# Second-layer expert folding in a gated cross-attention model: fourteen raw-weight slots, and routing's last products one fold from the end

## The chip, the cores and the metric

The kernel runs on one core of one Trainium2 chip. The metric is the device time of one execution in microseconds. TensorE (PE) does matrix products and transposes, ScalarE (ACT) and VectorE (DVE) move results from PSUM to SBUF and do elementwise work, GpSimd (POOL) issues gathers, and SyncE (SP) issues nearly all other transfers. A transfer raises a semaphore by 16 when it has landed.

## What is computed

Two layers over 1024 tokens of width 256, each a gated cross-attention and a gated mixture of experts. The change lies in the second layer's mixture: 32 experts, each with low-rank weight pairs, of which a token uses four.

```python
logits = xf @ gate_w.T
scores = jax.nn.softmax(logits, axis=-1)
tw, ti = jax.lax.top_k(scores, K)                 # K = 4 of E = 32
tw = tw / (tw.sum(-1, keepdims=True) + 1e-20)
rg, ru = xf @ Rg.T, xf @ Ru.T
def expert_fn(Ug_e, Cg_e, Uu_e, Cu_e, Ud_e, Cd_e, w_e, rg, ru):
    g = silu(rg @ Ug_e.T @ Cg_e.T)
    u = ru @ Uu_e.T @ Cu_e.T
    rd = (g * u) @ Rd.T
    return w_e[:, None] * (rd @ Ud_e.T @ Cd_e.T)
y = sum of expert_fn over the experts
x = x + tanh(g_ffn[1]) * (y + shared expert)
```

## The kernel before, in words

The program runs attention and mixture of the first layer, then attention and mixture of the second, on five engines with instruction streams written out by hand. Each engine works strictly in the order written; semaphores tie the engines together. There is no planner: the order of the code is the order of the work.

The second mixture (`f1` in each engine's part) has four stages.

*Folding and routing's input.* The pairs of each expert are multiplied into one matrix: `fold(e, slot, loads)` on PE (L1675) takes the raw weights of expert e out of `rawx[:, slot]`, 496 KB, and makes three products, two of 176 columns into bank `b4` or `b5` by turns and one of 256 columns into `b6`. ACT copies `b6` (L832) and then `b4` or `b5` (L833) into `Wf`, which holds all 32 folded experts. The product into `b6` waits until ACT has emptied `b6` of the expert before (`fold_down`). The first eight folds stand between the work on the eight token tiles: transposes (L1684) and the products that give logits and rows (L1690). The other 24 follow one on another; ahead of expert 15 (`RANK_AT`) PE does `ranks(L1)`, ahead of expert 27 (`TOKENS_AT`) `rows_tokens(L1)`.

*Routing.* From the logits DVE works out which experts each token takes and each row's slot, and builds the one-hot tiles `tile_hot` (L1009) and `row_hot` (L1013). POOL multiplies `tile_hot` by token numbers (L567). `rows_tokens` then makes the products with `te_col` (L1393) and of `tile_hot` with `row_hot` (L1398), from which DVE takes the list of tokens `token_of` (L1020) and the table of experts `te` (L1021).

*The pair loop.* Tokens sorted by expert are worked in 40 tiles, two at a time. For each tile POOL gathers 128 rows out of `row_table` into `rin` (L663); the gathers wait for `token_of`, and only four are out at a time. For each pair PE transposes two tiles of `rin` (stage X, L1713), ACT copies them to `rT` (L866), PE makes gate and up products (stage G, L1724) from `Wf` and from copies in `wG` (DVE) and `wX` (DMA from `Wf`, L535). Stages H (L1731), R (L1736) and Y (L1746) follow; results go out to `sorted_y` (L548). Stage X of a pair waits for the first tile's gather, transposes it, waits for the second's, and transposes that. The first X comes behind the last fold in PE's order, the first G behind the first X.

*The end.* POOL gathers each token's four results (L673), 32 gathers one after another, while the shared expert is worked out and everything is added to `X` and stored.

The raw weights are loaded by SP. Eight slots (`NRAW`) are filled while the second attention runs (L512); load e after that waits until fold e − 8 is done (L516). `row_table` is written (L525) between loads 25 and 26 (`TABLE_AT` is 2 within the last eight), after a wait for all `rows` copies. `rawx` lies where buffers of the first layer lay; `wG` and `wX` share its space.

Of the kernel before, what the change touches and what calls it, by code (L numbers as in the profile page):

```python
# [27 lines left out]
P = 128  # L28
SEQ, C, CKV = 64, 256, 64
# [9 lines left out]
FB = 88  # L39
# [12 lines left out]
E1, K1, I1, SI1, R1 = 32, 4, 176, 352, 128  # L52
# [6 lines left out]
PUNROLL = 4  # L59
SKEW = 4  # L60
PSKEW = 4
TABLE_AT = 2
ROUTE_TURNS = {13: 6, 14: 12}
TAIL0 = 3
KBD_DVE = 1
KG = 4
RANK_AT = 15
TOKENS_AT = 27
LN_CUTS = ((3, T), (T - 2, T), (1, 2, 4, T), (T - 1, T))
NRAW = 8  # L70

CO_ID, CO_MASK, CO_HM, CO_TRI, CO_ONE, CO_COS, CO_SIN, CO_IOTA, CO_TOK = 0, 128, 192, 200, 328, 456, 472, 488, 616
# [12 lines left out]
def col(t, n, width=None, off=0):  # L86

    return bass.ds(t * n + off, n if width is None else width)
# [64 lines left out]
def build(nc, a, out):  # L153
# [4 lines left out]
    with ctx:  # L158
        def sb(name, shape, dt=F32, stack=ctx, side="left"):
            return stack.enter_context(nc.sbuf_tensor(name, shape, dt, side=side))  # L160

        def sem(name):
            return ctx.enter_context(nc.semaphore(name))

        NIN, NOUT, NGOT = 4, 4, 4
# [105 lines left out]
        late = ExitStack()  # L271
        wG = sb("wG", [P, 4, 2, 2 * I1], stack=late)
        wX = sb("wX", [P, 8, WF], stack=late)
        late.close()
        rawx = sb("rawx", [P, NRAW, WEXP])
        wsh = sb("wsh_sb", [P, WSH])
# [15 lines left out]
        V1 = sb("V1", [P, T * 2 * NH * VW], stack=v1)  # L292
        v1.close()
        rows = sb("rows", [P, T * C])
        srT = sb("srT", [P, 2, C])
        red = sb("red", [P, 6, T])
        v8 = sb("v8", [P, T, 8])
        L1 = Routing(1, E1, K1, GR, NT, WF, sb)
        shg = sb("shg", [P, SI1])
        shh = sb("shh", [P, SI1])  # L300
        shT = sb("shT", [FB, 4 * P])
        srd = sb("srd", [P, P])
        lg = sb("lg", [P, T, E1])
        pr = sb("pr", [P, T, E1])
        i8 = sb("i8", [P, T, 8], U32)
# [4 lines left out]

        rin = sb("rin", [P, NIN, C])
        rT = sb("rT", [P, 2, C])
        gs = sb("gs", [P, 2, I1])
        hs = sb("hs", [P, 2, I1])
        hT = sb("hT", [FB, 2, 2 * P])
        rdT = sb("rdT", [P, 2, P])
        ysb = sb("ysb", [P, NOUT, C])
        wD = sb("wD", [P, 4, 2, C])

        S2 = ctx.enter_context(nc.psum_tensor("S2", [P, 1024], F32))
# [12 lines left out]
        def loaded(eng, name):  # L335
            eng.wait_ge(ld[name], 16 * len(LOADS[name]))

        ld_w0 = [sem(f"ld_w0_{n}") for n in range(T)]
        ld_v = [sem(f"ld_v_{n}") for n in range(3)]
        ld_exp = [sem(f"ld_exp_{n}") for n in range(NRAW)]  # L340
        tabled = sem("tabled")
        stored = sem("stored")
        setup = sem("setup")
# [18 lines left out]
        G = {n: sem(f"f1_{n}") for n in (  # L362
            "xn", "xT", "xTe", "rows_mm", "xTs", "rows", "srT", "sr_mm", "logits", "sub", "exp",
            "fold_mm", "fold_down", "fold", "sh_gu", "sh_silu", "sh_h", "sh_hT",
            "sh_hTe", "sh_rd", "sh_rde", "sh_y", "sh_res", "tR", "tRe", "wG", "wD", "mix")}
# [106 lines left out]
        @block.sync  # L472
        def _(sp):
            for name, dst in (("ctx", ctxk), ("consts", consts), ("k_w", kw), ("q_w", qw), ("x", X), ("gates", gates),
                              ("wo0", wo[0])):
                src = a[name]
                if name in ("x", "ctx"):
                    sp.dma_start(dst[:].rearrange("p (t c) -> p t c", t=T), src.rearrange("(t p) c -> p t c", p=P)
                                 ).then_inc(ld[lot[name]], 16)
                else:  # L480
                    sp.dma_start(dst[:], src).then_inc(ld[lot[name]], 16)

            for t in range(T):
                sp.dma_start(w0[:, col(t, SPLIT)], a["w0"][:, t * SPLIT:(t + 1) * SPLIT]).then_inc(ld_w0[t], 16)
                if t < 2:
                    half = slice(t * T * NH * VW, (t + 1) * T * NH * VW)
                    sp.dma_start(V0[:, half], a["vbd0"][:, half]).then_inc(ld_v[t], 16)
                if t == 1:
                    for name, dst in (("ctx_t", ctxT), ("wq1", wq1), ("wkv1", wkv1), ("wo1", wo[1])):
                        sp.dma_start(dst[:], a[name]).then_inc(ld[lot[name]], 16)  # L490
            def rows_out(n0, nt, src):

                with sp.Fori(0, nt // NOUT) as i:
                    for q in range(NOUT):
                        k = i * NOUT + q
                        sp.wait_ge(RW["tYe"], n0 + k + 2)
                        sp.dma_start(sorted_y[bass.ds(k * P, P), :], src[:, q, :]).then_inc(st_y[q], 16)

            table = row_table.rearrange("(t p) c -> p t c", p=P)  # L500
            sp.wait_ge(F["xn"], T)
            sp.dma_start(table, xn_all[:].rearrange("p (t c) -> p t c", t=T)).then_inc(tabled, 16)
            for n in range(NOUT):
                sp.sem_inc(st_y[n], 16)
            rows_out(0, NT0, r0_y)
            sp.dma_start(V1[:], a["vbd0"]).then_inc(ld_v[2], 16)
            sp.wait_ge(F["mix"], T * K0)
            for name, dst in (("wr1", wr1), ("wsh", wsh), ("rd", rdw), ("s_rd", srdw)):
                sp.dma_start(dst[:], a[name]).then_inc(ld[lot[name]], 16)

            for e in range(NRAW):
                sp.dma_start(rawx[:, e, :], a["wexp"][e]).then_inc(ld_exp[e], 16)  # L512
            def load_expert(e, q):

                sp.wait_ge(G["fold_mm"], e - NRAW + 2)
                sp.dma_start(rawx[:, q, :], a["wexp"][bass.ds(e, 1)].rearrange("e p c -> (e p) c")  # L516
                             ).then_inc(ld_exp[q], 16)

            with sp.Fori(1, E1 // NRAW - 1) as i:
                for q in range(NRAW):  # L520
                    load_expert(i * NRAW + q, q)
            for q in range(NRAW):
                if q == TABLE_AT:
                    sp.wait_ge(G["rows"], T)
                    sp.dma_start(table, rows[:].rearrange("p (t c) -> p t c", t=T)).then_inc(tabled, 16)  # L525
                load_expert(E1 - NRAW + q, q)

            experts = first_columns(L1, mybir.EngineType.SP, 3)

            def load_pair(n, first):  # L530
                for u in range(2):
                    if n >= 4:
                        sp.wait_ge(RW["tY"], NT0 + 2 * (n - 4) + u + 1)
                    ring = 2 * (n % 4) + u
                    sp.dma_start(wX[:, ring, :], Wf[:, bass.ds(first[2 * (n % 4) + u], WF)]).then_inc(ld_x[ring], 16)  # L535

            sp.wait_ge(RT["experts"], 2)
            first = experts(0, 8)
            sp.wait_ge(G["fold"], E1 + 2)
            for n in range(3):  # L540
                load_pair(n, first)
            for k in range(NT // 2):
                if k + 3 < NT // 2:
                    load_pair(k + 3, first)
                if k % 4 == 0 and k + 4 < NT // 2:
                    first = experts(2 * k + 8, 8)
                sp.wait_ge(RW["tYe"], NT0 + 2 * k + 3)
                sp.dma_start(sorted_y[k * 2 * P:(k + 1) * 2 * P, :].rearrange("(a p) c -> p a c", a=2),  # L548
                             ysb[:, k % 2 * 2:k % 2 * 2 + 2, :]).then_inc(st_y[k % 2 * 2], 16)

            with sp.Fori(0, T) as t:
                sp.wait_ge(G["mix"], t * K1 + K1)
                sp.dma_start(out[bass.ds(t * P, P), :], X[:, col(t, C)]).then_inc(stored, 16)
            sp.wait_ge(stored, 16 * T)
# [799 lines left out]
        def _(pe):  # L1354
# [302 lines left out]
            def f1():  # L1657
# [8 lines left out]

                def fold(e, slot, loads):

                    pe.wait_ge(ld_exp[slot], loads * 16)
                    pe.wait_ge(G["fold"], e + 1)  # L1670
                    o = 0
                    for bank, lo, n in (((b4, b5)[slot % 2], 0, I1), ((b4, b5)[slot % 2], I1, I1), (b6, 0, C)):
                        if bank is b6:
                            pe.wait_ge(G["fold_down"], e + 1)
                        ins = mm(bank[:, lo:lo + n], rawx[:, slot, o:o + R1], rawx[:, slot, o + R1:o + R1 + n],  # L1675
                                 start=True, stop=True)
                        o += R1 + n
                    ins.then_inc(G["fold_mm"], 1)

                for t in range(T):  # L1680
                    p = t % 2
# [12 lines left out]
                for e in range(T, E1):  # L1694
                    if e == RANK_AT:
                        ranks(L1)
                    if e == TOKENS_AT:
                        rows_tokens(L1)
                    fold(e, e % NRAW, e // NRAW + 1)
# [177 lines left out]
```

## Time and profile before

| | |
|---|---|
| runs | 461.05, 462.48, 466.17 us, median 462.48 us |
| profiled execution | 461.35 us, of which the span is 459.3 us |
| PE busy in the span | 382.1 us (83%) |
| DVE, ACT, POOL busy | 62%, 44%, 43% |
| second attention | about 195 to 259 us |
| folds and routing | about 259 to 315 us |
| pair loop | about 315 to 407 us |
| final gathers and sums | about 407 to 459 us |

Times in rows are counted from the start of the span. Busy PE means that a product was under way by the profile's model; matmuls overlap, so a PE that is busy throughout may still go at a pace that something else sets.
### The profile page before, as it was taken

The numbers are of one execution on the slowest core, as the hardware profiler recorded it, in microseconds if no ns is written. First come the engines' busy times: TensorE is split into PE (matmuls) and PEld (weight loads), VectorE is DVE, ScalarE is ACT, GpSimd is POOL, SyncE is SP. The second block draws the span as 40 slices with busy tenths as digits, with TensorE's granted clock in tenths as the row PEclk, the third lists the DMA queues.
The fourth block names the chain that finished last, engine by engine and source line by source line (L and its number), as shares of the span: only waits on it lengthen the run. The fifth ranks groups of instructions, "written<-read, shape, count | busy, mean of one in ns | idle before, by whom it ended". The sixth has DMA issues, their size and how long they took to land.

```text
span 459.3 us, 10587 instructions
## 1 busy us (share of the span) xinstructions
PE 382.1 (83%) x3600; PEld 295.5 (64%) x3601; DVE 284.1 (62%) x727; ACT 204.2 (44%) x477; POOL 198.3 (43%) x194
## 2 busy tenths in 40 slices
PE   0668897767999989797998799997999999987970
PEld 0326675557999988275886577774767767656750
DVE  3677987596566644738777314842766767535662
ACT  1226786312444422217454366555656656622220
POOL 3266845836544204762330210064544444027771
PEclk9999999799999999668899999998999999999895
DMA  8990000201344427212900067996687887523441
GB/s 272 327 390 13 1 3 1 93 1 47 100 118 114 103 68 265 69 46 81 382 27 3 1 210 214 366 367 207 214 279 259 276 279 253 174 92 116 139 125 57
DMA packets 33224, 70.60 MB, mean 154 GB/s; under 512 B 5494, under 2 KB 17998, under 8 KB 32806
## 3 DMA queue, kind: packets, MB, share of 16 engines
q1 hardware_dynamic: 27814, 55.46, 33.9%
q0 software_dynamic: 5376, 14.69, 11.8%
q8 instruction: 21, 0.34, 0.3%
q14 instruction: 13, 0.11, 0.1%
HBM read 46.15 MB, written 11.53 MB: 126 GB/s over the span
## 4 chain that ended last, share of the span: by engine, by line
PE 58%; DVE 14%; POOL 9%; issue 6%; ACT 6%; DMA 4%; ACTq 1%; SPq 1%; POOLq 0%; DVEq 0%
PE b L1675 8%; POOL got L673 6%; PE S L1724 5%; PE b L1472 3%; PE b L1746 3%; PE b L1736 3%; PE T L1458 3%; PE S L1449 2%; PE S L1531 2%; PE b L1531 2%; PE S L1532 2%; PE S L1533 2%; PE S L1690 2%; PE b L1429 2%; PE b L1713 2%
## 5 line engine op out<-in xcount | busy, mean ns | idle before, releaser
L673 POOL DMA_INDIRECT got<-sorted_y,slot x48 | 46.7, 972 | 51.3 <-DMA sorted_y<-ysb 19.2
L663 POOL DMA_INDIRECT rin<-row_table,token_of x40 | 39.2, 981 | 46.0 <-PE b L1713 35.6
L1675 PE MATMUL b<-rawx 128*128 128x176 f32 (+1 forms) x192 | 40.3, 348 | 1.1 <-ACT Asf L826 0.7
L1675 PEld LDWEIGHTS b<-rawx 128*128 128x128 f32 x192 | 29.2, 189 | 9.0 <-ACT Wf L832 5.7
L663 POOL DMA_INDIRECT r_in<-row_table,token_of x24 | 22.9, 955 | 26.4 <-PE b L1620 23.3
L389 POOL TENSOR_TENSOR Kbd<-kT,consts_sb 128x1024 f32<-128x1024 f32 x14 | 26.6, 1902 | 16.7 <-PE S L1449 16.7
L1724 PE MATMUL S<-Wf,rT 128*32 x160 | 29.2, 325 | 4.7 <-DMA wX<-Wf 2.1
L596 POOL TENSOR_TENSOR wlo<-w_sb,whi 128x745 fp32r<-128x745 f32 x16 | 28.1, 1774 | 10.0 <-DVE xn_all L929 4.1
L577 POOL TENSOR_TENSOR root<-root,halves 128x1 f32<-128x1 f32 (+6 forms) x10 | 9.8, 977 | 51.8 <-DVE root L922 51.6
L1724 PE MATMUL S<-wG,rT 128*32 128x176 f32 x320 | 29.4, 326 | 0.0
L1724 PE MATMUL S<-wX,rT 128*32 128x176 f32 x160 | 29.3, 326 | 0.0
L1298 DVE COPY wG<-Wf 128x352 f32 x80 | 22.8, 345 | 8.0 <-issue 8.0
L1073 DVE TENSOR_REDUCE mx<-S 128x16 f32<-128x1024 f32 x16 | 19.6, 1222 | 12.1 <-PE S L1449 12.1
L1302 DVE COPY hT<-T 88x512 f32<-88x512 f32 x20 | 13.7, 687 | 21.0 <-PE T L1731 21.0
L862 ACT ACTIVATE wD<-Wf 128x256 f32 x80 | 26.5, 407 | 0.0
L870 ACT ACTIVATE gs<-S 128x176 f32<-128x176 f32 x40 | 12.4, 317 | 27.3 <-PE S L1724 27.3
L1724 PEld LDWEIGHTS S<-Wf,rT 128*32 128x32 f32 x160 | 15.9, 112 | 12.6 <-issue 10.1
L1472 PEld LDWEIGHTS b<-V,PT 128*64 128x64 f32 x512 | 17.1, 143 | 10.4 <-ACT PT L722 6.0
L1472 PE MATMUL b<-V,PT 128*64 128x34 f32 x512 | 18.8, 230 | 5.6 <-ACT V L754 3.1
L722 ACT ACTIVATE PT<-T 128x1024 f32<-128x1024 f32 x16 | 16.4, 1023 | 11.0 <-PE T L1458 11.0
L1746 PE MATMUL b<-Wf,rdT 128*32 x80 | 20.6, 379 | 0.7 <-ACT rdT L873 0.6
L1449 PE MATMUL S<-Kbd,qs 64*64 64x256 f32 x256 | 21.1, 440 | 0.0
(281 smaller groups left out, 1156.4 us busy)
## 6 DMA issues: line engine op xcount, KB each, us to landing
rawx<-in_wexp SPq DMA_DIRECT2D x32, 496.0 KB, 5.3
wX<-Wf SPq DMA_DIRECT2D x40, 304.0 KB, 3.8
w_sb<-in_w SPq DMA_DIRECT2D x8, 745.0 KB, 19.2
sorted_y<-ysb SPq DMA_DIRECT2D x20, 256.0 KB, 2.3
sorted_y<-r_y SPq DMA_DIRECT2D x24, 128.0 KB, 1.7
V<-in_vbd SPq DMA_DIRECT2D x2, 1088.0 KB, 12.6
V<-in_vbd SPq DMA_DIRECT2D x1, 2176.0 KB, 8.1
X<-in_x SPq DMA_DIRECT2D x1, 1024.0 KB, 7.4
```

The source lines that it names most:

```text
L389: return engine.tensor_tensor(Kbd[:, p, :].rearrange("p (b h k) -> p b h k", b=4, h=KG), kT[:, col(t, C)].rearrange("p (b k) -> p b k", b= ...
L596: g.tensor_tensor(wlo[:, col(u, LOW)], w0[:, col(u, LOW)], whi[:, col(u, LOW)], ALU.subtract).then_inc(AT["split_lo"], 1)
L663: g.indirect_dma_start(dst[:, n % NIN, :], None, row_table[:, :], bass.IndirectOffsetOnAxis(ap=L.token_of[:, n:n + 1], axis=0)).then_inc(l ...
L673: g.indirect_dma_start(dst[:, t % NGOT, k * C:(k + 1) * C], None, sorted_y[0:L.NT * P, :], bass.IndirectOffsetOnAxis(ap=L.slot[:, k * T + ...
L862: ins = s_.activation(wD[:, 2 * b + u, r, :], Wf[:, bass.ds(first[u][r] + 2 * I1, C)], ACT.Copy)
L1073: v.tensor_reduce(mx[:, p, :], scores, AX_X, ALU.max).then_inc(s["max"], 1)
L1298: ins = v.tensor_copy(wG[:, 2 * b + u, r, :], Wf[:, bass.ds(first[u][r], 2 * I1)])
L1449: ins = mm(S2h[g][SEQ * q:SEQ * q + SEQ, h * C:(h + 1) * C], qs[half, p, h * P + SEQ * q:h * P + SEQ * q + SEQ], Kbd[half, p, (h * 2 + q) ...
L1472: ins = mm(b5[SEQ * q:SEQ * q + SEQ, j * 2 * VW:(j + 1) * 2 * VW], PT[:, j * P + SEQ * q:j * P + SEQ * q + SEQ], (V0, V1)[layer][:, col(t, ...
L1675: ins = mm(bank[:, lo:lo + n], rawx[:, slot, o:o + R1], rawx[:, slot, o + R1:o + R1 + n], start=True, stop=True)
L1724: ins = mm(S2h[u][r * GR:(r + 1) * GR, h * I1:(h + 1) * I1], rT[:, u, h * P + r * GR:h * P + (r + 1) * GR], w, start=True, stop=True)
L1746: ins = mm(b7[r * GR:(r + 1) * GR, u * C:(u + 1) * C], rdT[:, u, r * GR:(r + 1) * GR], w, start=True, stop=True)
```

## The change

`NRAW` goes from 8 to 14. Twelve buffers that only the pair loop and the shared expert use (`rT`, `gs`, `hs`, `hT`, `rdT`, `ysb`, `wD`, `srT`, `shg`, `shh`, `shT`, `srd`) move into the space that `rawx` covers, which makes the room. Slots 8 to 13 count their loads on six semaphores that were used once for the first layer's weights, so that the counts waited for there are one load higher. SP's loop over loads is written out; the write of `row_table` stands ahead of load 22. `TOKENS_AT` goes from 27 to 31.

```diff
-TABLE_AT = 2
+TABLE_AT = 22
-TOKENS_AT = 27
+TOKENS_AT = 31
-NRAW = 8
+NRAW = 14
...
         wX = sb("wX", [P, 8, WF], stack=late)
+        rT = sb("rT", [P, 2, C], stack=late)
+        gs = sb("gs", [P, 2, I1], stack=late)
...
+        ysb = sb("ysb", [P, NOUT, C], stack=late)
+        wD = sb("wD", [P, 4, 2, C], stack=late)
...
         late.close()
         rawx = sb("rawx", [P, NRAW, WEXP])
...
+        W0_TWICE = 6
         ld_w0 = [sem(f"ld_w0_{n}") for n in range(T)]
-        ld_exp = [sem(f"ld_exp_{n}") for n in range(NRAW)]
+        ld_exp = [sem(f"ld_exp_{n}") for n in range(NRAW - W0_TWICE)] + ld_w0[:W0_TWICE]
...
             for e in range(NRAW):
                 sp.dma_start(rawx[:, e, :], a["wexp"][e]).then_inc(ld_exp[e], 16)
-            def load_expert(e, q):
-
-                sp.wait_ge(G["fold_mm"], e - NRAW + 2)
...
+            for e in range(NRAW, E1):
+                if e == TABLE_AT:
+                    sp.wait_ge(G["rows"], T)
+                    sp.dma_start(table, rows[:].rearrange("p (t c) -> p t c", t=T)).then_inc(tabled, 16)
+                sp.wait_ge(G["fold_mm"], e - NRAW + 2)
+                sp.dma_start(rawx[:, e % NRAW, :], a["wexp"][e]).then_inc(ld_exp[e % NRAW], 16)
...
-                    pe.wait_ge(ld_exp[slot], loads * 16)
+                    pe.wait_ge(ld_exp[slot], (loads + (1 if slot >= NRAW - W0_TWICE else 0)) * 16)
```

On PE, the end of the folds. `b4`, `b5` and `b6` are the PSUM banks that folds write, `T2` the one of routing. Before, `rows_tokens` stands after fold 26, with five folds (two rows each) behind it:

```order
L1675 MATMUL b6<-rawx 128x256
L1393 MATMUL T2<-consts_sb,te_col1 1x32
L1393 MATMUL T2<-consts_sb,te_col1 1x64
L1393 MATMUL T2<-consts_sb,te_col1 1x32
L1393 MATMUL T2<-consts_sb,te_col1 1x8
L1393 MATMUL T2<-consts_sb,te_col1 1x16
L1393 MATMUL T2<-consts_sb,te_col1 1x8
L1398 MATMUL T2<-tile_hot1,row_hot1 128x40 x32
L1675 MATMUL b5<-rawx 128x176 x2
```

Of the change, the same place up to the first rows of the pair loop (lines are seven lower from here on in the file, so L1668 is the fold, L1391 the products with `tile_hot`):

```order
L1386 MATMUL T<-consts_sb,te_col 1x8
L1386 MATMUL T<-consts_sb,te_col 1x16
L1386 MATMUL T<-consts_sb,te_col 1x8
L1391 MATMUL T<-tile_hot,row_hot 128x40 x32
L1668 MATMUL b<-rawx 128x176 x2
L1668 MATMUL b<-rawx 128x256
L413 TENSOR_LOAD te
L1706 MATMUL b<-consts_sb,rin 128x128 x4
```

Routing's last products have moved behind four more folds; a single fold is left between them and the first X.

On SP, the loads of raw weights. Before, the end of the loop over loads 8 to 23 and what follows it:

```order
L519 REGISTER_ALU
L519 COMPARE_AND_BRANCH
L516 DMA rawx<-in_wexp 128x992 x2
L525 DMA row_table<-rows 128x8x256
L516 DMA rawx<-in_wexp 128x992 x6
L412 TENSOR_LOAD te
```

Of the change, all of it:

```order
L510 DMA srdw<-in_s_rd 88x512
L513 DMA rawx<-in_wexp 128x992 x14
L519 DMA rawx<-in_wexp 128x992 x8
L517 DMA row_table<-rows 128x8x256
L519 DMA rawx<-in_wexp 128x992 x10
L413 TENSOR_LOAD te
```

Six loads have moved to the front, where nothing is waited for, and the write of `row_table` stands four loads earlier. On DVE, ACT and POOL the instructions and their order are the same as before.

## Rows read from the trace of the kernel before

**Rows 1.** The page: busy us of each engine, share of the span, instructions

```profile
PE 382.1 (83%) x3600; PEld 295.5 (64%) x3601; DVE 284.1 (62%) x727; ACT 204.2 (44%) x477; POOL 198.3 (43%) x194
```

**Rows 2.** The chain, folds and stages G: start, length, engine, tile, line

```profile
264.68 1.03 PE b L1675 x6
...
290.82 15.21 PE b L1675 x72
306.03 0.59 PE T L1393 x12
...
307.52 6.25 PE b L1675 x30
...
314.77 2.54 DMA wX<-Wf
...
317.54 2.58 PE S L1724 x32
...
320.91 0.61 ACT rT L866
...
321.64 1.44 PE S L1724 x32
```

**Rows 3.** Timeline of one fold: start, length, engine, line, work [idle before, releaser]

```profile
293.37 0.38 ACT L832 ACTIVATE Wf<-b 128x256 f32 x1 [0.53 <-PE b L1675]
...
293.80 1.03 PEld L1675 LDWEIGHTS b<-rawx 128*128 128x128 f32 x6 [0.24 <-ACT Wf L832]
...
294.65 0.38 ACT L832 ACTIVATE Wf<-b 128x256 f32 x1 [0.55 <-PE b L1675]
```

**Rows 4.** Stretches: us, busy us of each engine, PEclk, DMA share, GB/s

```profile
290.00:306.00 16.00, 16.00 (x91) 11.62 (x90) 11.79 (x21) 8.86 (x24) 6.94 (x4) 1.00 1.03 395
306.00:314.00 8.00, 7.76 (x75) 5.90 (x74) 0.42 (x2) 3.78 (x11) 3.92 (x4) 1.00 0.55 204
```

**Rows 5.** DMA issues, 302 to 302.5: the last raw load, median us to landing

```profile
rawx<-in_wexp SPq DMA_DIRECT2D x1, 496.0 KB, 8.6
```

**Rows 6.** Timeline from the last copy of rows to the copy before the first G

```profile
281.23 0.38 ACT L845 ACTIVATE rows<-S 128x256 f32 x1
...
297.89 6.94 POOL L567 TENSOR_TENSOR tile_hot<-tile_hot,consts_sb 128x320 f16<-128x320 f16 x4 [17.66 <-DVE tile_hot L1009]
...
307.56 0.20 DVE L1020 CAST token_of<-T 128x40 int32<-128x40 f32 x1 [4.67 <-PE T L1398]
...
308.54 1.06 POOL L663 DMA_INDIRECT rin<-row_table,token_of  x1 [3.71 <-DVE token_of L1020]
...
309.91 0.95 POOL L663 DMA_INDIRECT rin<-row_table,token_of  x1 [0.30 <-issue]
...
315.15 0.63 PE L1713 MATMUL b<-consts_sb,rin 128*128 128x128 f32 x4 [1.39 <-issue]
...
315.88 0.60 ACT L866 ACTIVATE rT<-b 128x512 f32<-128x512 f32 x1 [1.22 <-PE b L1713]
```

**Rows 7.** DMA issues of three short stretches (308, 315.5, 317 us): gathers of rin

```profile
rin<-row_table,token_of POOLq DMA_INDIRECT x1, 2.8
...
rin<-row_table,token_of POOLq DMA_INDIRECT x1, 3.5
...
rin<-row_table,token_of POOLq DMA_INDIRECT x1, 4.5
```

**Rows 8.** Stretches as in rows 4: one tile of the second attention each

```profile
222.38:227.96 5.58, 5.55 (x77) 4.52 (x77) 3.94 (x7) 3.12 (x5) 1.89 (x1) 1.00 1.02 405
...
233.53:239.11 5.58, 5.55 (x78) 4.52 (x77) 4.36 (x8) 3.12 (x5) 1.89 (x1) 1.00 0.00 0
```

**Rows 9.** Stretches as in rows 4: half microseconds around the first G

```profile
316.50:317.00 0.50, 0.00 (x0) 0.00 (x0) 0.50 (x3) 0.50 (x1) 0.28 (x1) 0.91 1.00 375
...
320.50:321.00 0.50, 0.50 (x6) 0.35 (x5) 0.34 (x1) 0.09 (x1) 0.13 (x1) 1.00 0.85 327
```

**Rows 10.** Timeline, POOL: the first of the final gathers

```profile
409.29 0.95 POOL L673 DMA_INDIRECT got<-sorted_y,slot  x1 [19.24 <-DMA sorted_y<-ysb]
```

More of the change, by code:

```diff
@@ L273, in build @@
         wX = sb("wX", [P, 8, WF], stack=late)
+        rT = sb("rT", [P, 2, C], stack=late)
+        gs = sb("gs", [P, 2, I1], stack=late)
+        hs = sb("hs", [P, 2, I1], stack=late)
+        hT = sb("hT", [FB, 2, 2 * P], stack=late)
+        rdT = sb("rdT", [P, 2, P], stack=late)
+        ysb = sb("ysb", [P, NOUT, C], stack=late)
+        wD = sb("wD", [P, 4, 2, C], stack=late)
+        srT = sb("srT", [P, 2, C], stack=late)
+        shg = sb("shg", [P, SI1], stack=late)
+        shh = sb("shh", [P, SI1], stack=late)
+        shT = sb("shT", [FB, 4 * P], stack=late)
+        srd = sb("srd", [P, P], stack=late)
         late.close()
@@ L294, in build @@
         rows = sb("rows", [P, T * C])
-        srT = sb("srT", [P, 2, C])
         red = sb("red", [P, 6, T])
@@ L298, in build @@
         L1 = Routing(1, E1, K1, GR, NT, WF, sb)
[L299 to L302, printed above, removed]
         lg = sb("lg", [P, T, E1])
@@ L312, in build @@
         rin = sb("rin", [P, NIN, C])
[L313 to L319, printed above, removed]
         S2 = ctx.enter_context(nc.psum_tensor("S2", [P, 1024], F32))
@@ L512, in _ @@
                 sp.dma_start(rawx[:, e, :], a["wexp"][e]).then_inc(ld_exp[e], 16)
-            def load_expert(e, q):
-                sp.wait_ge(G["fold_mm"], e - NRAW + 2)
[L516 to L523, printed above, removed]
+            for e in range(NRAW, E1):
+                if e == TABLE_AT:
                     sp.wait_ge(G["rows"], T)
                     sp.dma_start(table, rows[:].rearrange("p (t c) -> p t c", t=T)).then_inc(tabled, 16)
-                load_expert(E1 - NRAW + q, q)
+                sp.wait_ge(G["fold_mm"], e - NRAW + 2)
+                sp.dma_start(rawx[:, e % NRAW, :], a["wexp"][e]).then_inc(ld_exp[e % NRAW], 16)
             experts = first_columns(L1, mybir.EngineType.SP, 3)
```

## Prediction, made before the changed kernel ran

> **What bounds the kernel now.** I read the page first, then the chain of waits, then the stretch from 255 to 325 us by timeline, waits and stretches. PE is busy for 83% of the span [rows 1], and in the second mixture the chain lies almost wholly on it: folds, routing's last products, folds again, then the pair loop [rows 2]. So what the change is worth shows in three numbers: the pace of the folds, the start of the first G, and whatever sets that start.
>
> The pace of the folds comes in two values. Between tiles a fold takes 1.03 us on the chain; in the run of folds it takes 15.21 / 12 = 1.27 us, and 6.25 / 5 = 1.25 us after routing's products [rows 2]. The timeline shows what makes the difference [rows 3]. ACT empties `b6` for one expert at 293.37 and for the next at 294.65, 1.28 us apart. PE's weight loads stand still for 0.24 us and go on at 293.80, which is 0.05 us after ACT's 0.38 us copy has ended, and the profile names that copy as the releaser. From there to ACT's next start are 0.85 us, and ACT had been waiting for PE. This is a closed ring: copy of `b6`, then the product into `b6`, then the next copy. The 0.24 us are about the difference of the two paces.
>
> The transfers run at their limit for part of this time: a share of 1.03 and 395 GB/s from 290 to 306 [rows 4]. That looks like a load-bound stretch, since 508 kB per 1.28 us is 397 GB/s. But from 306 to 314 the share is only 0.55 and the folds go no faster (1.25 us, or 1.28 us by ACT's starts). The ring sets the pace, and transfers merely keep up. They keep up with little to spare: the last raw load takes 8.6 us to land [rows 5] after its slot's fold, and seven folds of 1.28 us, 9.0 us, lie between.
>
> **The change part by part.**
>
> *Six more slots: 0 us.* They take work off the queue from 290 to 306, where no fold waits for it. Six loads move to where the second attention runs. At 405 GB/s they need 6 × 508 kB / 405 GB/s = 7.5 us, hidden behind attention: a tile takes 5.58 us with transfers at a share of 1.02 and 5.58 us with none [rows 8]. They then have until about 282 us, over 40 us after they land; without that cover the price would be those 7.5 us. The gain of having more slack is bounded by the pace with no run at `b6` at all, 24 × (1.28 − 1.03) = 6 us; I take 0, since the releaser is ACT and not a load, and keep the 6 us for a rival.
>
> *The write of `row_table`: 0 us.* SP's wait for all rows moves ahead of load 22; behind it in SP's queue are loads 22 to 31. It ends when the last rows are copied, at 281.6 us [rows 6], while fold 22 comes near 300 us. Its reader, the first gather, comes no earlier than 308 us.
>
> *The buffers that share `rawx`: 0 us.* Their first writers come after the last fold anyway: `rT` is copied after the first X, which stands behind all folds on PE [rows 6]. The order of DVE, ACT and POOL is the same, and no wait is added on them. Had a writer been earlier, it would cost at most what it is earlier by.
>
> *`rows_tokens` four folds later: this is the price.* Before, it starts at 306.03 and ends at 307.52 [rows 2]. Its inputs were ready at 297.89 + 6.94 = 304.83, when POOL ended [rows 6], so at 306.03 it waits for hardly anything. Four folds of 1.28 us put its start at 306.03 + 5.12 = 311.15. The folds as a whole end where they ended, at 313.8. Everything behind `token_of` shifts by 5.1 us: the first gather from 308.54 to 313.66, the second from 309.91 to 315.03 [rows 6]. Before, both gathers had landed well before the first X at 315.15, which waited for register loads, not for them. Now the first X waits for them.
>
> The second gather decides. Gathers took 2.8 us from issue to landing on a quiet queue, and 3.5 and 4.5 us beside the `wX` loads [rows 7]. `wX` goes out from 314.77 [rows 2], 0.26 us ahead of the second gather, so it meets only the beginning of that traffic. I take 3.2 us, between the quiet value and the nearer busy one, and keep 2.8 and 4.5 for the range. Landing is then at 318.23.
>
> After that come the second half of X, 0.37 us (half of the 0.73 us from X's start to `rT`'s), `rT` itself, 0.60 us, and 0.12 us to the first product (as ahead of the second G, where `rT` ends at 321.52 and G starts at 321.64 [rows 2]): 1.09 us. The first G starts at 319.32 instead of 317.54, **1.8 us later**. With 2.8 us it is 1.4 later, with 4.5 us 3.1 later. What held the first G before, `wX` until 317.31 [rows 2], is no longer the last.
>
> The Trainium skill, "DMA: Bandwidth & Descriptors", section "Anatomy of one DMA — SWDGE (gpsimd) path", puts such a transfer at about 2.0 us plus its bytes over 436 GB/s, an estimate of 2.3 us for 128 rows of 1 KB; the sum would then be 0.9 us later. The trace's shortest is 2.8 us, and that decides.
>
> *PE's clock.* The first G already runs at the lower level: 2.58 us against 1.44 us for the second [rows 2]. The granted clock falls between 316.5 and 317, after PE has stood nearly idle since 313.8, and is full again at 320.5 [rows 9]. PE will stand idle longer before the first G now, with one half of X in between. I let the same G be slow (0 us), and bound the term by one G either way: 1.1 us less if it runs at the full level, 1.1 us more if the second is slow too.
>
> *The sum.* Past the first G all stages are tied to PE's own progress: the gathers to X, `wX` and the copies to stages of earlier pairs. The final gathers begin when the last rows of `sorted_y` have landed [rows 10] and follow one another. I find no place that would absorb a shift. So 0 + 0 + 0 + 1.8 + 0 = 1.8 us: span 461.1, own time 461.35 + 1.8 = 463.15 us. The median of the runs shown lies 1.1 us above the profiled time; on it the sum is 464.3. I say 463.8, between the two.
>
> **The rivals.**
>
> *A: loads set the pace, and folds speed up.* For it: a transfer share of 1.03, and a gap that repeats with every fold. If all 24 folds went at 1.03 us, `rows_tokens` would start near 311.15 − 23 × 0.25 = 305.4, just after its inputs; the second gather would go out at 309.3, land at 312.5, and the first G would start at 313.6, 4 us early: 457.4 by the own time, 458.5 on the median. Against it: the pace with half-idle transfers, and the named releaser. 7 in 100. The Trainium skill, "Perfetto Trace Analysis", section "Identifying the Most-Contended Engine" and what follows it, says that a gap which keeps repeating can mean too few buffers in SBUF or PSUM for the next tile. By that rule slots would help; here the trace says that the buffer lacking is the one PSUM bank `b6`, which the change leaves alone.
>
> *B: slower than that.* `wX` stands ahead of the second gather. Six such loads, 304 KB each, are out at once, 1.87 MB or 4.7 us at 395 GB/s; if the gather gets through only behind them, from 316 on, it lands at 320.7, and the first G starts at 321.8, 4.3 us late: 465.6 by the own time, 466.8 on the median. It decides wherever the gather lands after 319. For it: 4.5 us for the gather issued at 317. Against it: gathers beside `wX` did land before the last of it. 13 in 100, of which about two thirds would reach 1%.
>
> *C: the shift costs nothing.* The second gather would have to land by 316.45, 1.4 us after its issue, half the shortest seen; or the first G, being later, runs at the full clock, 1.8 − 1.1 = 0.7 us: 462.1 and 463.2. 10 in 100.
>
> **How the numbers follow.** My forecast has 70 in 100, A 7, B 13, C 10. The terms give 463.15 − 0.4 − 1.1 = 461.6 at the least and 463.15 + 1.3 + 1.1 = 465.6 at the most by the own time, 462.8 to 466.7 on the median. With C and part of B, and only A and the upper part of B left out, I give 461.0 to 467.0. One per cent, about what a measurement of this kernel can tell from no change, is 4.6 us: under 457.9 lies only the far side of A (5 in 100), over 467.1 the upper part of B (9), the rest is the same (86).
>
> **What the profile would show.** Right: ACT's copies of `b6` still 1.28 us apart; `rows_tokens` near 311 and the last fold's end near 313.8; the first gather near 313.7; the first X waiting for a gather, not for register loads; the first G near 319.3; everything later shifted by the same. Wrong: folds closer than 1.2 us (A), a second gather that lands after 319 (B), or a first G of 1.4 us (C). The forecast falls if folds turn out to be paced by their loads, or if the pair loop has slack that takes the shift in.

## The result, and the profile after

Over twenty runs each, the kernel after takes 467.7 us in the median (463.32 to 470.85) and the kernel before 464.5 us (461.05 to 469.11). The ratio is 1.0060, with an interval of 1.0033 to 1.0086: 2.8 us slower (1.5 to 4.0). The change is within 1%, and the median is above the predicted range (461.0 to 467.0) by 0.7 us. The medians lie 3.2 us apart; the ratio leaves out three runs, two of after and one of before, that fell in a slower state. The profiled execution of after took 465.79 us, with a span of 463.7 us; that of before 461.35 and 459.3.

The busy times hardly moved. This row of the page of after answers to [rows 1]:

```profile
PE 383.3 (83%) x3600; PEld 296.9 (64%) x3601; DVE 285.5 (62%) x727; ACT 204.4 (44%) x477; POOL 196.9 (42%) x194
```

The chain of waits of after, folds to the third G (start, length, engine, tile, line; lines lie 7 lower than in before), answers to [rows 2]:

```profile
290.80 20.33 PE b L1668 x96
311.13 0.58 PE T L1386 x12
311.71 0.91 PE T L1391 x32
312.63 1.14 PE b L1668 x6
...
318.68 0.70 PE b L1706 x2
...
320.19 2.58 PE S L1717 x32
322.77 1.00 PE b L1706 x4
...
324.58 1.44 PE S L1717 x32
...
328.54 1.40 PE S L1717 x32
```

The run of folds begins at 290.80, as it did (290.82), and goes at 20.33 / 16 = 1.27 us a fold, as it did. `rows_tokens` starts at 311.13. The last fold ends at 313.8. Up to here the two executions differ by nothing but the place of `rows_tokens`. Then they part: the first G starts at 320.19 and not 317.54 (2.65 us later), the second at 324.58 and not 321.64 (2.94 later).

ACT's copies of `b6` on the timeline of after, against [rows 3]:

```profile
293.35 0.38 ACT L825 ACTIVATE Wf<-b 128x256 f32 x1 [0.53 <-PE b L1668]
...
294.63 0.38 ACT L825 ACTIVATE Wf<-b 128x256 f32 x1 [0.55 <-PE b L1668]
```

They are 1.28 us apart, with six more slots as without. The timeline of after from the write of `row_table` to the first X, put together from SP, POOL, DVE and PE, answers to [rows 6]:

```profile
281.62 0.38 SPq L517 DMA_DIRECT2D row_table<-rows  x1
...
313.65 1.06 POOL L656 DMA_INDIRECT rin<-row_table,token_of  x1 [8.84 <-DVE token_of L1013]
315.01 0.95 POOL L656 DMA_INDIRECT rin<-row_table,token_of  x1 [0.30 <-issue]
...
314.75 7.40 SPq L528 DMA_DIRECT2D wX<-Wf  x8
...
316.00 2.65 DVE L1291 COPY wG<-Wf 128x352 f32 x8 [2.92 <-issue]
...
316.46 0.48 PE L1706 MATMUL b<-consts_sb,rin 128*128 128x128 f32 x2 [2.72 <-DMA rin<-row_table,token_of]
318.68 0.69 PE L1706 MATMUL b<-consts_sb,rin 128*128 128x128 f32 x2 [1.73 <-DVE wG L1291]
```

The first X is in two halves now, one at each gather's landing. For the second half the profile names DVE's copies into `wG` as the releaser, but X does not wait for them: they merely end at 318.65, when the gather lands too. The DMA issues of after at 313.7 and 315.0, the first two gathers, against [rows 7]:

```profile
rin<-row_table,token_of POOLq DMA_INDIRECT x1, 2.8
...
rin<-row_table,token_of POOLq DMA_INDIRECT x1, 3.6
```

And the stretches of after around the first G (us, busy us of each engine, PEclk, DMA share, GB/s), against [rows 9]:

```profile
316.00:317.00 1.00, 0.48 (x2) 0.20 (x2) 1.00 (x4) 0.00 (x0) 0.73 (x1) 0.87 0.88 309
317.00:323.00 6.00, 3.50 (x36) 2.02 (x37) 1.99 (x6) 2.37 (x4) 3.09 (x4) 0.50 0.95 333
```

PE runs at 0.50 (1.2 GHz) from 317 to 323. Before, it was back at 1.00 at 320.5. A longer low stretch is not by itself a mark of the change: `slots_only` below, which has `rows_tokens` where before has it, shows one too.

The span of after is 4.4 us longer, more than the 2.9 us at the second G. The rest is the pair loop in this one execution. First and last start of one kind of product of stage G, in before and in after (line and operation, count, ns min/median/max, first to last start):

```profile
L1724 PE MATMUL S<-Wf,rT x160: 312/313/502, 317.5 to 399.0; 128*32 x160
```

```profile
L1717 PE MATMUL S<-Wf,rT x160: 312/313/501, 320.2 to 403.4; 128*32 x160
```

That is 81.5 us in before and 83.2 in after. In the first experiment below, whose first G starts where that of before does, it is 83.7 (317.4 to 401.1). Over all fourteen kernels profiled here it lies between 81.5 and 84.7, with that of before the shortest. A single execution's loop is uncertain by more than the 1.7 us, so these are not put down to the change.

### The profile page after: what moved, and what is told of

It is laid out like the page before. It is cut to its first block, busy times and chain, and to the rows that moved or that the text cites. A ratio compares the mean times of both kernels' runs of the same rounds, so it can differ in the third digit from the quotient of the medians.

```text
span 463.7 us, 10536 instructions
## 1 busy us (share of the span) xinstructions
PE 383.3 (83%) x3600; PEld 296.9 (64%) x3601; DVE 285.5 (62%) x727; ACT 204.4 (44%) x477; POOL 196.9 (42%) x194
## 4 chain that ended last, share of the span: by engine, by line
PE 61%; DVE 14%; POOL 7%; issue 6%; ACT 5%; DMA 3%; ACTq 1%; DVEq 0%; SPq 0%; POOLq 0%
PE b L1668 8%; PE S L1717 6%; POOL got L666 4%; PE b L1739 4%; PE b L1729 3%; PE b L1465 3%; PE T L1451 3%; PE S L1442 2%; PE b L1706 2%; PE S L1524 2%; PE b L1524 2%; PE S L1525 2%; PE S L1526 2%; PE b L1526 2%; PE S L1683 2%
## 5 line engine op out<-in xcount | busy, mean ns | idle before, releaser
L656 POOL DMA_INDIRECT rin<-row_table,token_of x40 | 38.2, 956 | 51.4 <-PE b L1706 35.8
L1668 PE MATMUL b<-rawx 128*128 128x176 f32 (+1 forms) x192 | 40.3, 347 | 1.1 <-ACT Asf L819 0.7
L1668 PEld LDWEIGHTS b<-rawx 128*128 128x128 f32 x192 | 29.1, 189 | 9.1 <-ACT Wf L825 5.7
```

The lines of the kernel that those rows point to most:

```text
L656: g.indirect_dma_start(dst[:, n % NIN, :], None, row_table[:, :], bass.IndirectOffsetOnAxis(ap=L.token_of[:, n:n + 1], axis=0)).then_inc(l ...
```

## The experiments

Since loops differ between executions, three times are read from each profile beside the measured ratio: from the end of `ranks` (290.82 in before, where the last run of folds begins) to the start of the first, second and third G, in us.

| kernel | first G | second G | third G | ratio to before, interval |
|---|---|---|---|---|
| before | 26.72 | 30.82 | 34.74 | 1 |
| after | 29.39 | 33.78 | 37.74 | 1.0060 [1.0033, 1.0086] |
| slots_only | 26.71 | 31.17 | 35.78 | 0.9979 [0.9948, 1.0009] |
| late_only | 30.08 | 34.53 | 38.46 | 1.0038 [1.0007, 1.0069] |
| late_29 | 26.89 | 32.06 | 36.12 | 1.0029 [1.0000, 1.0059] |
| held | 29.41 | 33.84 | 37.65 | 1.0041 [1.0016, 1.0066] |
| wg_later | 31.36 | 35.64 | 39.46 | 1.0095 [1.0061, 1.0129] |
| wg_twice | 29.44 | 33.84 | 38.77 | 1.0111 [1.0068, 1.0154] |
| held_all | 30.73 | 35.75 | 39.90 | 1.0076 [1.0041, 1.0111] |
| warm | 29.13 | 32.61 | 36.63 | 0.9998 [0.9966, 1.0031] |
| banks_8 | 26.50 | 30.69 | 34.51 | 0.9962 [0.9939, 0.9986] |
| banks_14 | 27.32 | 31.49 | 35.30 | 0.9996 [0.9969, 1.0024] |
| banks_14_at27 | 25.25 | 29.66 | 33.60 | 0.9931 [0.9900, 0.9961] |
| best_warm | 25.26 | 28.26 | 32.99 | 0.9932 [0.9900, 0.9965] |

The third G and the ratio rank the kernels roughly alike, though not to the microsecond: an interval alone reaches 1.1 to 2 us either way.

### The two parts of the change by themselves

`slots_only` is after with `rows_tokens` back at fold 27.

```diff
-TOKENS_AT = 31
+TOKENS_AT = 27
```

> The change with routing's last products put back ahead of fold 27; the fourteen slots, the shared buffers and the earlier write of row_table stay. My theory (the whole cost is the late position of these products, the slots give nothing): the time of the kernel before, within 1 us, first G near 317.5, folds 1.28 us apart. Rival (the slots or the shared space cost something by themselves): 2 to 3 us over the kernel before. Rival (loads paced the folds): 3 us or more under it.

463.68 us, and before 464.26. Its chain:

```profile
290.68 15.21 PE b L1668 x72
305.89 0.58 PE T L1386 x12
...
314.63 2.53 DMA wX<-Wf
...
317.39 2.57 PE S L1717 x32
319.97 1.05 PE b L1706 x4
...
321.87 2.22 PE S L1717 x32
```

15.21 us for twelve folds, to the digit as with eight slots. Fourteen slots by themselves give nothing that can be measured.

Behind the first G this profile differs from that of before all the same: the X between the two stages G takes 1.05 us and the second G 2.22, the clock being at 0.50 until 323.5. Before has 1.44 for the second G [rows 2], and this for the X:

```profile
320.12 0.71 PE b L1713 x4
```

So how long PE stays at the lower clock differs between executions even with `rows_tokens` in one place. Beside `slots_only`, after is 2.7 us later at the first G, 2.6 at the second and 2.0 at the third.

`late_only` is before with `rows_tokens` at fold 31 and eight slots still.

```diff
-TOKENS_AT = 27
+TOKENS_AT = 31
```

> The kernel before, eight slots, with routing's last products ahead of fold 31 instead of 27. My theory: it takes the whole loss of the change, 2 to 3.5 us over the kernel before, with the second gather issued at 315.0 and the first G at 319.5 to 320.3. Rival (the loss comes from the slots): the time of the kernel before.

467.04 us, and before 464.26. The loss is there without the slots. Its chain shows the second gather on the path, and ahead of it a load of raw weights:

```profile
296.61 9.51 DMA rawx<-in_wexp
...
316.46 3.66 DMA rin<-row_table,token_of
...
320.17 0.70 PE b L1713 x2
...
321.69 2.57 PE S L1724 x32
```

One fold waits 0.63 us for that load. In before no fold of the last run of folds waits for a load, nor in any of the eleven profiles with fourteen slots. So with the products late the slots do save something: the first G of after comes 0.7 us earlier than that of `late_only`. The ratios, 1.0060 and 1.0038, are too coarse to show it.

`late_29` is after with `rows_tokens` at fold 29.

```diff
-TOKENS_AT = 31
+TOKENS_AT = 29
```

> The changed kernel with routing's last products ahead of fold 29, two folds later than before instead of four. My theory (only what the second gather is late beyond the first G's other conditions is lost): the second gather goes out at 309.9 + 2.6 = 312.5 us and lands before 316, the first G still starts when wX has landed, near 317.5, and the time is that of the fourteen slots with products ahead of fold 27 (463.7 us), within 1 us. Rival (every fold of delay costs its share): half of the loss, 1.5 to 2 us above that.

466.54 us, and before 464.71 in the same runs: I had expected no loss, and part of it seems to be there, though the interval begins at 1.0000. The first two gathers go out 2.3 us ahead of `wX` at the least, land in 2.8 us each, and the first X waits for nothing. But the gathers behind them now run beside `wX`, and this is its chain:

```profile
315.57 3.91 DMA wX<-Wf
...
319.71 1.40 PE S L1717 x16
```

This is the second load of the pair. It takes 3.91 us where the same load took 2.6 in `slots_only`, and the second half of the first G waits for it. The first G ends at 319.71 + 1.40 = 321.11, 1.0 us later than before. In `held` below the loads of later pairs are out of the way and this load still takes 3.8 us. So a later `token_of` has two prices: gathers land later beside the `wX` loads, and `wX` beside the gathers.

### Why the second gather lands late

Four kernels, all made from after, ask what makes 2.8 us into 3.6.

`held`: SP sends `wX` of the second and third pair only when the second gather has landed.

```diff
             for n in range(3):
+                if n == 1:
+                    sp.wait_ge(ld_in[1], (NT0 // 4 + 1) * 16)
                 load_pair(n, first)
```

> The changed kernel, but SP sends the wX loads of pairs 1 and 2 only when the second gather has landed. My theory (the second gather took 3.65 us instead of 2.8 because it meets the wX loads): landing in 2.8 to 3.2 us, first G 0.4 to 0.9 us earlier, near 319.5 in place of 320.2; the second G must not come later for it. Rival (a gather takes that long at this place anyway): landing in 3.65 us, first G unchanged. The time moves by less than 1 us either way.

466.77 us. The gather is issued at 315.57 and X's second half starts at 319.25, 3.68 us later. In after it is 318.68 − 315.01 = 3.67 us, so nothing has changed. The later pairs' `wX` are not what holds it up.

In after, late_only, warm, banks_14 and held the landing fell within 0.06 us of the end of DVE's eight copies into `wG`. The next two kernels ask whether that is a cause. `wg_later` lets DVE begin them when the gather has landed; `wg_twice` makes each of the copies twice, the first for nothing.

```diff
                 dve.wait_ge(G["fold"], E1 + 2)
+                dve.wait_ge(ld_in[1], (NT0 // 4 + 1) * 16)
                 row_pair_order(dve, step, ...
```

> The changed kernel, with one wait more: DVE begins its eight copies into wG only once the second gather of rows has landed. In the changed kernel and in three experiments the second gather's landing fell together with the end of these copies (318.65 and 318.68 in the changed kernel), 3.65 us after its issue. Theory 1 (the copies hold the gather up): without copies beside it the second gather lands about 2.8 us after its issue, near 317.8; X's second half starts there and the first G near 319.3 instead of 320.19, though the copies now end near 320.3; time 0.8 us less than the changed kernel's, 466 to 467 on the same runs. Theory 2 (the landing and the end of the copies fall together by chance, and the wX loads or the queue make it 3.6 us): landing stays near 318.7, X there, copies only then, first G not before 320.2; time as the changed kernel's or a little more.

```diff
+                            if isinstance(n, int):
+                                for r in range(2):
+                                    ins = v.tensor_copy(wG[:, 2 * b + u, r, :], Wf[:, bass.ds(first[u][r], 2 * I1)])
+                                c.step(ins)
                             for r in range(2):
                                 ins = v.tensor_copy(wG[:, 2 * b + u, r, :], Wf[:, bass.ds(first[u][r], 2 * I1)])
```

> The changed kernel, with each of DVE's first eight copies into wG made twice, the first time for nothing: they last about 5.4 us instead of 2.65, from 316.0 to about 321.4, and those of the first pair end near 318.7. Theory 1 (the copies hold the gather up until the last of them): the second gather lands near 321.4, X's second half starts there, the first G near 322.9; time about 2.7 us above the changed kernel's. Theory 2 (chance): the gather lands near 318.7 as in the changed kernel, and the first G stays near 320.2; time as the changed kernel's. If the gather can slip in between copies, something between: near 318.7 to 319.5.

The copies are no cause. The chain of `wg_later`, where DVE stands still meanwhile:

```profile
316.13 3.59 DMA rin<-row_table,token_of
319.76 0.70 PE b L1707 x2
```

And that of `wg_twice`, whose copies last to 321.1:

```profile
314.99 3.66 DMA rin<-row_table,token_of
318.70 0.70 PE b L1710 x2
```

The gather lands 3.59 us after its issue with no copies, and 3.66 with twice as many. Theory 1 of both expectations falls; the two ends had only fallen together. `wg_later` also lost 2 us more at the first G than I had expected: my wait stood ahead of the reading of expert columns that the copies need, 2.9 us of "issue" in after's row above, so that these came behind the gather too (copies from 322.48).

`held_all` holds back all of `wX`, the first pair's 608 KB too.

```diff
             for n in range(3):
+                if n == 0:
+                    sp.wait_ge(ld_in[1], (NT0 // 4 + 1) * 16)
                 load_pair(n, first)
```

> The changed kernel, with SP holding back all wX loads, those of the first pair too, until the second gather of rows has landed. So far the second gather lands 3.6 to 3.7 us after its issue wherever the first pair's wX loads go out 0.25 us ahead of it (with the copies of DVE moved away, doubled, with the later pairs' wX held, with PE kept busy), and 2.8 us where it was issued over 2 us ahead of them. Theory 1 (the first pair's two wX loads, 608 KB, take the queue's engines just ahead of it): landing in 2.8 to 2.9 us, so X's second half starts about 317.9 instead of 318.68; but wX then lands about 2.5 us later than that, near 320.4, so that the first G starts near 320.6, 0.4 us later than in the changed kernel, and the gathers behind the second are no faster; time within 1 us of the changed kernel's. Theory 2 (the second gather is slow by itself, so close behind the first and so late): landing 3.6 us still, X's second half at 318.7, the first G near 321.4; time 1 to 2 us above the changed kernel's.

Its chain, and the copies on DVE's timeline:

```profile
315.98 2.84 DMA rin<-row_table,token_of
...
319.66 4.34 DMA wX<-Wf
...
324.24 1.40 PE S L1719 x16
```

```profile
316.96 2.65 DVE L1293 COPY wG<-Wf 128x352 f32 x8 [2.91 <-issue]
```

The gather lands in 2.84 us, in the middle of DVE's copies (316.96 to 319.61). So the first pair's two `wX` loads, the first of them issued 0.26 us ahead of the gather in after, cost it 0.8 us, and nothing else that was tried does. My estimate of what follows was off: I had the first G at 320.6 and the time within 1 us of after's, but `wX` now ran beside four more gathers, and a load of it took 4.34 us; the first G started at 322.49, its second half at 324.24, and the time is 469.1 us (before: 465.72).

### The clock

`warm` is after with products whose result is thrown away where PE would wait: two of 512 columns behind the last fold, one more ahead of each half of the first X, and one of 256 behind it.

```diff
+                def idle_products(count, n=512):
+                    for _ in range(count):
+                        mm(T2h[0][:, 0:n], ident, consts[:, 0:n], start=True, stop=True)
+                idle_products(2)
...
+                            if isinstance(n, int) and n == 0:
+                                idle_products(1)
...
+                        if isinstance(n, int) and n == 0:
+                            idle_products(1, 256)
```

> The changed kernel with products without use on PE (identity by constants, into a bank that is free then) between the last fold and the first G, so that PE does not stand idle. My theory (the lower clock costs part of the loss): granted clock 1.00 throughout, the second half of X 0.37 us instead of 0.70, the first G 1.44 instead of 2.58, the X after it 0.6 instead of 1.0; the second G 1.5 to 2 us earlier than in the changed kernel, and the time lower by as much. Rival (the clock is not what stretches them): the same durations as in the changed kernel.

465.35 us. One stretch of it, as in after above, and its second half of X:

```profile
317.00:323.00 6.00, 4.24 (x46) 2.26 (x44) 2.16 (x8) 3.00 (x5) 3.85 (x5) 1.00 0.98 346
```

```profile
318.47 0.44 PE L1713 MATMUL b<-consts_sb,rin 128*128 128x128 f32 x2 [0.81 <-DMA rin<-row_table,token_of]
```

The clock stays at 1.00, half an X takes 0.44 us instead of 0.69, and the second G comes 33.78 − 32.61 = 1.2 us earlier than in after, not the 1.5 to 2 that I had expected. The pause before the first G costs after that much in clock. Most of it is no part of the loss, since before pays for a first G of 2.58 us too. And a faster PE runs into the gathers. The X of the third pair, ahead of the third G, waits in `warm` for this one, issued beside the `wX` loads:

```profile
319.85 5.67 DMA rin<-row_table,token_of
```

By the ratio `warm` takes the whole loss back; by its profile it takes 1.1 of 3.0 us at the third G. Which is nearer stays open.

### The bank, and a version that beats both

The prediction said that the folds wait for `b6`. These kernels send the third product of every second expert from 9 on to `b7` instead, which is free then.

```diff
+                down = lambda e: b7 if e > T and e % 2 else b6
...
-                    for bank, lo, n in (((b4, b5)[slot % 2], 0, I1), ((b4, b5)[slot % 2], I1, I1), (b6, 0, C)):
-                        if bank is b6:
-                            pe.wait_ge(G["fold_down"], e + 1)
+                    for bank, lo, n in (((b4, b5)[slot % 2], 0, I1), ((b4, b5)[slot % 2], I1, I1), (down(e), 0, C)):
+                        if bank is down(e):
+                            pe.wait_ge(G["fold_down"], e + 1 if e <= T else e)
```

ACT reads the bank to match. `banks_8` is before with this edit, `banks_14` is after with it, `banks_14_at27` is `banks_14` with `rows_tokens` at fold 27.

> The kernel before, but for experts 9, 11, ... 31 the third product of a fold goes into bank b7 and ACT empties that, so that the product into b6 no longer waits for the copy one fold back. My theory (ring of b6): folds come closer than 1.28 us where transfers allow it; with eight slots one load of 508 kB per fold at about 400 GB/s takes 1.27 us, so now the loads pace them and the folds' end moves by less than 3 us, with PE waiting for rawx loads in the trace. Rival (folds are paced by their loads already): folds stay at 1.28 us and no wait changes. Time: 0 to 3 us under the kernel before.

> The changed kernel with the same two banks by turns. My theory: ring and loads are both gone, folds run 1.03 to 1.10 us apart, the last fold ends near 308 to 309 and routing's last products start near 305.5 to 306, held by their inputs (POOL's tile_hot ends at 304.8); the first G near 314, 3 to 4 us ahead of the kernel before, and 5 to 6 us under the changed kernel in time. Rival (folds paced by something else, such as weight loads): 1.28 us apart as now, time of the changed kernel.

> Fourteen slots, two banks by turns for the third product, routing's last products ahead of fold 27. With products ahead of fold 31 the folds ran 1.15 us apart on average and ended 2.1 us early, but the first G waited for the second gather. My theory: the products now start at 304.9, when their inputs are ready, the second gather lands by 312, and the first G waits for wX alone, 3.7 us after the last fold, near 315.4: 2 us under the kernel before in time, 2.5 us under the same kernel with products ahead of fold 31. Rival (the loop takes the gain back): time of the kernel before.

With two banks the chains show 2.29 us for two folds, 1.15 each, not the 1.03 to 1.10 that I had expected of `banks_14`; what sets the 1.15 us was not tried. The first line is of `banks_8`, the others of `banks_14_at27`:

```profile
297.24 9.69 DMA rawx<-in_wexp
```

```profile
290.56 2.15 PE b L1670 x12
292.72 2.29 PE b L1670 x12
...
305.42 0.91 PE T L1391 x32
...
313.06 2.52 DMA wX<-Wf
...
315.81 2.58 PE S L1719 x32
```

With eight slots a load is on the chain as soon as the bank is not; with fourteen none is. So fourteen slots become of use behind the second bank: the first G of `banks_14_at27` comes 1.25 us earlier than that of `banks_8`. Their ratios, 0.9931 and 0.9962, have intervals that overlap. `banks_14_at27` beats both kernels: 461.58 us where before takes 464.71, 0.9931 [0.9900, 0.9961]. `banks_8` beats before by itself. `banks_14`, with `rows_tokens` late, gains nothing on before: its second gather again takes 3.6 us beside `wX`. I had expected its first G near 314 and 5 to 6 us off the time of after; it came at 318.07, and the ratios differ by about 3 us.

`best_warm` is `banks_14_at27` with four thrown-away products, 512 and 256 columns before the first X and the same behind it.

> A version meant to beat both kernels: fourteen slots, rows_tokens ahead of fold 27 as before the change, the third product into two banks by turns, and four products whose result is thrown away (512 and 256 columns between the last fold and the first X, and the same between the first X and the first G), where PE otherwise waits. Without these four the first G ran at half the full clock, 2.51 us, and its second followed at 320.22. Theory 1 (the clock falls because PE stands still): granted clock near 1.0 from 312 to 320, first G still near 315.8 since wX lands then, but 1.4 us long, and the second G near 319.0; time about 1.2 us under the same kernel without them, near 460.5 where the kernel before has 464.7. Theory 2 (the useless products delay X or the clock falls anyway): G at 316 or later, 2.5 us long; time 461.5 to 463.

```profile
316.14 2.53 DMA wX<-Wf
...
318.91 1.58 PE S L1728 x32
...
321.91 1.44 PE S L1728 x32
...
326.64 1.40 PE S L1728 x32
```

The first G takes 1.58 us instead of 2.58 and the second comes 3.0 us after it instead of 4.4. The third comes only 0.6 us earlier by the table; PE's 1.44 us of waiting ahead of it is put down to "issue". 461.06 us and 0.9932: no difference from `banks_14_at27` that can be measured.

## Why the prediction was right and wrong

**Slots, 0 us: right, with a thin margin.** The pace of 1.27 us and ACT's distance of 1.28 us stayed, and `slots_only` gave 0.9979 with 1 inside its interval. Rival A falls: the loads did not set the pace. But the term took the slots by themselves. With eight slots and late products a fold did wait 0.63 us for its load (`late_only`); the fourteen slots spared after that wait. The reason given, the ring at `b6`, is borne out by the banks, which brought it to 1.15 us.

**`row_table` and shared buffers, 0 us: right.** The write went out at 281.62 (281.6 in the prediction), 32 us ahead of the first gather, and no new wait appears on the buffers.

**`rows_tokens` later: the mechanism right, the size too small.** Start 311.13 (311.15 forecast), first gather 313.65 (313.66), second 315.01 (315.03), first X waiting for a gather. Then two parts of the term miss. "I take 3.2 us" for the landing: X's second half started 3.67 us after the issue, at 318.68 and not 318.23, +0.45. From there to the first G the sum had 1.09 us, with "0.37 us (half of the 0.73 us …)" for the half of X; it took 320.19 − 318.68 = 1.51, +0.42. Together 0.87, the difference between 319.32 and 320.19. In `warm`, at the full clock, the second stretch took 1.27 us (318.47 to 319.74), so about 0.24 of the 0.42 is the lower clock; the rest is that half an X takes more than half of 0.73 us. `held_all` shows the cause of the first: the first pair's two `wX` loads, the first 0.26 us ahead of the gather. The prediction thought that it "meets only the beginning of that traffic", and it does, but just that beginning costs 0.8 us. It is Rival B's place at a fifth of its price (0.45 us of the 2.5 between 318.23 and 320.7); B itself, a landing after 319, falls, and so does C.

**Clock, "0 us": right for the two stages G, too small for X.** The first G took 2.58 us and the second 1.44, as forecast. But X's second half now fell into the low stretch as well: the 0.24 us counted above. The X between the two stages G took 1.00 us instead of 0.71, so that the second G is 2.94 us later than before and not 2.65. These 0.29 us are not shown to be the change's. PE's clock was low for longer than in before in all eight profiles with `rows_tokens` behind fold 27 and no thrown-away products, but in `slots_only` too, where that X took 1.05 us. So the term that the sum had at 1.8 us measured 2.65 at the first G; the ratio says 2.8 (1.5 to 4.0).

**The base: "I say 463.8, between the two".** This is the larger part of the miss. The sum stood on 461.35 us, one execution, and 462.48, the median of three; twenty runs give 464.5, so the profiled execution lies 3.2 us under the median. Taking 1.8 us from 463.8 leaves a base of 462.0, 2.5 us too low. 464.5 + 2.65 = 467.2, near the 467.7 found. With the loss as summed, 464.5 + 1.8 = 466.3 would have stayed in the range; it took both misses to leave it. The bounds of the terms held (a landing of 3.6 us lies within 2.8 to 4.5), but they stood on a base whose own uncertainty was not in the range: three runs that span 5.1 us do not fix a median to 1 us.

**Landing on a quiet queue.** The estimate of 2.3 us from the Trainium skill, "DMA: Bandwidth & Descriptors", section "Anatomy of one DMA — SWDGE (gpsimd) path", lies below all gathers seen here: 2.8 us on a quiet queue, 3.6 beside two loads, and up to 5.8 in after for those further back. The trace decided rightly against it.

## What to carry over

Moving a small step later is free only up to the point where what hangs on it meets other traffic: look at what will be in the queue when its transfers go out. Here the nearer busy gather's 3.5 us would have been the better price than one between it and the quiet 2.8. More slots help only when the loads are what the consumer waits for. Here one PSUM bank stood ahead of them by a little: the slots showed in profiles only, where the bank was doubled and where `rows_tokens` no longer stood between the folds. And a forecast of an absolute time needs the base's own spread in its range.

## What the runs showed of the hardware

A landing that ends with another engine's work, in five executions to 0.06 us, need not hang on it. The Trainium skill, "SBUF — State Buffer", section "SBUF: two separate sides", says that a transfer issued from GpSimd can stand still while DVE copies fp32 from SBUF to SBUF. For this gather no run shows it: 3.59 us without copies, 3.66 us with them doubled, 2.84 us with them running but `wX` gone. In after POOL's own part of the gather ended at 315.96, just ahead of the copies at 316.00. The third gather of `held_all`, which POOL issued at 317.24 amid the copies, landed in 2.8 us as well.

PE's granted clock fell to 0.50 between 316 and 317 in after, PE having stood still from 313.8 to 316.46, and stayed there through the second half of X, the first G and the X behind it; with a few products in the pause it stayed at 1.00 (`warm` and `best_warm`).

The pair loop, from the first to the last of its stages G, took 81.5 to 84.7 us from kernel to kernel, without a clear order by what was changed. What sets it was not tried.
